# A graph layer on one core: the queue that loads the node tiles, and the place of the edge loads in SP's order

**Profile.** The page is one execution under the profiler, slowest core; times in us unless marked ns, Lnnn a source line. Parts: engine busy times, 40 slices in busy tenths (PEclk is TensorE's granted clock), DMA queues, the critical chain, the costliest instruction groups (busy, mean ns, idle before and its releaser), DMA issues.

```text
span 650.4 us, 16385 instructions
## 1 busy us (share of the span) xinstructions
PE 591.6 (91%) x3723; PEld 469.6 (72%) x3723; DVE 566.7 (87%) x1489; ACT 571.6 (88%) x1330; POOL 453.3 (70%) x596
## 2 busy tenths in 40 slices
PE   1049899998999989998999989999899999999997
PEld 0037778786787767877787868787687878777886
DVE  6578899997899969999699978999699999999974
ACT  0876799997999979997999989999799999999992
POOL 1668878777577876787588885887668878788310
PEclk9999999999999989999899989999899999999999
DMA  6474678787778868877777876787678788874224
GB/s 212 135 219 138 201 246 266 220 262 223 216 234 257 252 197 232 259 236 226 228 242 228 259 207 221 230 269 220 195 244 260 228 258 239 247 241 156 103 99 151
DMA packets 148369, 142.38 MB, mean 219 GB/s; under 512 B 55375, under 2 KB 93516, under 8 KB 148308
## 3 DMA queue, kind: packets, MB, share of 16 engines
q10 hardware_dynamic: 52338, 99.64, 46.2%
q1 hardware_dynamic: 86562, 22.85, 15.4%
q0 software_dynamic: 9408, 19.29, 10.0%
HBM read 90.51 MB, written 51.20 MB: 218 GB/s over the span
## 4 chain that ended last, share of the span: by engine, by line
PE 70%; DVE 9%; ACT 7%; DMA 5%; issue 5%; ACTq 2%; POOL 2%; DVEq 0%; SPq 0%; POOLq 0%
PE ps_o L956 22%; PE ps_u L945 21%; PE ps_h L938 12%; PE ps_h L930 10%; PE ps_o L952 5%; DMA xs_t<-in_x,pair_t 4%; ACT h_t L820 4%; DVE stats L488 2%; DVE sel L659 1%; ACT hT L833 1%; POOL z_t L437 1%; DVE o_t L675 1%; ACTq L314 1%; DVE m_lo L629 1%; ACT m_hi L828 1%
## 5 line engine op out<-in xcount | busy, mean ns | idle before, releaser
L423 POOL DMA_INDIRECT xs_t<-in_x,pair_t x294 | 287.4, 978 | 84.8 <-issue 66.4
L820 ACT ACTIVATE h_t<-x_t,nbias,rstd 128x128 f32<-128x128 f32 x784 | 321.4, 489 | 0.8 <-DVE nbias L600 0.5
L956 PEld LDWEIGHTS ps_o<-w_sb,uT 128*128 128x128 f32 x1568 | 209.6, 195 | 72.0 <-issue 65.9
L945 PE MATMUL ps_u<-hT,w_sb 128*128 128x512 f32 x392 | 207.5, 611 | 15.6 <-ACT hT L833 15.3
L437 POOL TENSOR_SCALAR z_t<-xs_t,rstd,nbias 128x128 f32<-128x128 f32 x282 | 162.8, 581 | 82.0 <-DVE nbias L600 60.9
L956 PE MATMUL ps_o<-w_sb,uT 128*128 128x128 f32 x1568 | 210.2, 278 | 0.0
L675 DVE TENSOR_TENSOR o_t<-ps_o,x_t 128x512 f32<-128x512 f32 x196 | 134.8, 688 | 51.4 <-PE ps_o L956 41.7
L488 DVE BATCH_NORM_STATS2 stats<-x_t 128x6 f32<-128x256 f32 x392 | 146.7, 416 | 0.0
L930 PE MATMUL ps_h<-ident,h_t 128*128 128x128 f32 x784 | 120.0, 276 | 19.9 <-issue 19.9
L838 ACT ACTIVATE uT<-ps_u,b_sb 128x512 f32<-128x512 f32 x196 | 132.8, 678 | 2.6 <-PE ps_u L945 2.6
L938 PE MATMUL ps_h<-sel,m_hi 128*128 128x344 f32 (+1 forms) x392 | 125.8, 335 | 10.2 <-DVE m_lo L629 10.2
(11 more groups left out here) (68 smaller groups left out, 160.5 us busy)
## 6 DMA issues: line engine op xcount, KB each, us to landing
out<-o_t ACTq DMA_DIRECT2D x97, 512.0 KB
x_t<-in_x ACTq DMA_DIRECT2D x91, 512.0 KB, 5.6
ea_t<-in_edge_attr SPq DMA_DIRECT2D x294, 64.0 KB
pair_t<-in_pairs SPq DMA_DIRECT2D x294, 1.0 KB
xs_t<-in_x,pair_t POOLq DMA_INDIRECT x294, 2.7
x_t<-in_x SPq DMA_DIRECT2D x6, 512.0 KB, 9.2
x_t<-in_x ACTq DMA_DIRECT2D x2, 256.0 KB
out<-o_t ACTq DMA_DIRECT2D x1, 256.0 KB
```

What stands on the lines that cost most here:

```text
L423: pool.indirect_dma_start(out=xs_t[:, p, w, :], out_offset=None, in_=x, in_offset=bass.IndirectOffsetOnAxis(ap=pair_t[:, p, w, 0:1], axis= ...
L820: last = sc.activation(h_t[:, c % H_SLOTS, j, :], x_t[:, c, j, :], ACT.Relu, bias=nbias[:, k, o + j:o + j + 1], scale=rstd[:, k, o + j:o + ...
L945: te.matmul(ps_u[c % 2][:], w1_sb[:], hT[:, c % 4, :], start=True, stop=True).then_inc(psu_ready, 1)
L956: last = te.matmul(ps[:, 128 * j:128 * j + 128], uT[:, c % 4, 128 * j:128 * j + 128], w2_sb[:], start=(j == 0 and not with_b2), stop=(j == ...
```

**Starting point.**

| | before |
|---|---|
| time, median of 3 (lowest to highest) | 655.42 us (651.14 to 655.49) |
| profiled execution: time, span | 652.18 us, 650.4 us |
| mean granted clock | 0.987 |
| TensorE busy (PE) | 591.6 us, 91% |
| ScalarE busy (ACT) | 571.6 us, 88% |
| VectorE busy (DVE) | 566.7 us, 87% |
| GpSimd busy (POOL) | 453.3 us, 70% |
| queue of ScalarE (q10) | 99.64 MB, 46.2% of 16 engines |
| queue of SP (q1) | 22.85 MB, 15.4% |
| queue of GpSimd (q0) | 19.29 MB, 10.0% |

**Reference program.**

```python
# x (100000, 128), src and dst (25000,) with dst sorted, edge_attr (25000, 128), all float32 or int32
h = jnp.maximum(_layernorm(x, axis=-1), 0.0)
msg = jax.nn.relu(h[src] + edge_attr)
agg = jax.ops.segment_sum(msg, dst, num_segments=x.shape[0])
t = (1.0 + eps) * h + agg
t = jax.nn.relu(t @ W1 + b1)
out = x + (t @ W2 + b2)
```

**Modification.** The node loads leave ScalarE's step and go into SP's step, behind the edge loads of the same step, with a wait for `o_ready` of their own. SP's edge loads (both kinds) are placed eight blocks further ahead in SP's program: those of the first eight blocks stand in front of the pipeline. The loads of blocks 12 to 23 of x, which ScalarE issued in its first twelve steps, are issued by SP in its first twelve steps. ROUNDS stays 7: the first round, a loop over six more, and the rest.

```diff
 STORE_LAG = 18
-ROUNDS = (N_BLOCKS - (U - STORE_LAG)) // U
+EDGE_LEAD = 8
+ROUNDS = (N_BLOCKS - EDGE_LEAD) // U
...
+            def edge_step(i, c, lag):
+                run(lambda i, c: at_least(sp, v_ready, pair_no(i, c) - UP + 1), i, c, lag)
+                run(lambda i, c: load_edges(i, c, pair_t, pairs, pair_loaded), i, c, lag)
+                run(lambda i, c: load_edges(i, c, ea_t, edge_attr, ea_loaded), i, c, lag + ATTR_LAG)
+
             def step(i, c):
                 if c % 2 == 0:
 
-                    run(lambda i, c: at_least(sp, v_ready, pair_no(i, c) - UP + 1), i, c)
-                    run(lambda i, c: load_edges(i, c, pair_t, pairs, pair_loaded), i, c)
-                    run(lambda i, c: load_edges(i, c, ea_t, edge_attr, ea_loaded), i, c, ATTR_LAG)
+                    edge_step(i, c, -EDGE_LEAD)
+                    if isinstance(i, int) and i == 0 and X_EARLY + c < U:
+                        load_x(sp, 0, X_EARLY + c)
+                    if not (isinstance(i, int) and i * U + c < STORE_LAG):
+                        run(lambda i, c: sp.wait_ge(o_ready, no(i, c) + 2), i, c, STORE_LAG)
+                        run(lambda i, c: load_x(sp, i, c), i, c, STORE_LAG - U)
...
             with sp.If(ordinary(sp) == 0):
-                pipeline(sp, step, ATTR_LAG)
+                for c in range(0, EDGE_LEAD, 2):
+                    edge_step(0, c, 0)
+                pipeline(sp, step, STORE_LAG)
...
             def step(i, c):
-                if isinstance(i, int) and i == 0 and c % 2 == 0 and X_EARLY + c < U:
-                    load_x(act, 0, X_EARLY + c)
                 if (c - STORE_LAG) % 2 == 0:
                     run(store, i, c, STORE_LAG)
-
-                    if not (isinstance(i, int) and i * U + c < STORE_LAG):
-                        run(lambda i, c: load_x(act, i, c), i, c, STORE_LAG - U)
                 run(copy_h, i, c, COPY_LAG)
```

**After the run.** Slower: a run takes 1.7% more time than it did.

The changed kernel takes 665.57 us (659.69 to 666.64, four runs) against 655.09 us before: a ratio of 1.0169, with a 95% interval of 1.0129 to 1.0209. It is slower, by 1.3 to 2.1%.

The account below looks back on a forecast made before the run. The prediction took TensorE to bound the kernel once the pipeline is full, at 2.94 us a block. It summed 655.4 + 3.5 (start) + 1 (SP's slips) - 2 (ScalarE's restarts) to about 658 us, range 649 to 670.

Parts of the forecast that it names:

- 5.4 of the 5.88 us, it fits barely; slips of a round cost perhaps 1 us in all: SP's loop: 4.6 us plus about 0.8 us for node load and wait, per two blocks; slips add perhaps 1 us.
- taking the node loads off ScalarE frees almost nothing; 2 us at most: ScalarE: DMA issues hide behind its pipeline in the steady stage; only loop restarts gain, 2 us at most.
- 2.93 us gap: ScalarE's loop restart at 307 us: load between store and gap, given 0.3 us in each of six rounds.
- strongest way to the other side: ScalarE's restart loses 1.5 us in six rounds, start slips only 1 us: about 647 us; faster by over 1%, 0.17.
- the later gathers slip by 3 to 4 us, +3.5 us at the start: Start: six node loads among SP's first edge loads, 3 us of issue and 512 KB ahead of pair_t, cost +3.5 us.

**Why the prediction's time nearly held and its reasons did not.**

The prediction was 658 us (range 649 to 670), with most of its chance on a change within 1%; the kernel came out 1.7% slower, inside the range. The measured outcome is the sum of two large terms, and the sum that gave 658 us had neither. That the time lay in the range was luck.

**The main cause of the slowdown: at every jump back of its loop SP stands still, and it has no slack left for that.** In the changed kernel SP executes nothing for 3.8 to 4.6 us after the jump and for about 1 us a little later, 25.75 us in five jumps. Whether it does so depends on where the loop lies in SP's program. With 60 idle instructions put in front, so that the same loop lies elsewhere and every transfer keeps its place, the changed kernel took 640.35 us in place of 665.57 us, and its instruction packets fell from 74 to 50. The same 60 instructions in the kernel with the move alone (node loads on SP, edge loads left in their old place) raised it from 638.78 to 660.93 us, and its packets from 49 to 75. As ratios to the kernel before measured beside each, that is 1.0169 to 0.9822 and 0.9793 to 1.0167: the stall costs 23 to 24 us. The stalled kernels have 25 packets more, five for each jump on average and 0.21 MB in all, which points to SP's own code being fetched again. The traces show no other sign of what SP waits for, so the dependence on the place is shown and the fetch is inferred.

The Trainium skill, page "Runtime: NRT & Kernel Launch", section "Instruction fetch mechanics", says that code comes in blocks of 16 KiB, or 256 instructions, that most engines hold two of them, and that a taken branch to a target outside these two has to fetch it before it goes on. What the runs show fits that: SP's body has by its records about 26 instructions for a pair, some 310 in all, so that it crosses one border or two by where it begins, and a shift of 60 can change which. The traces show neither the addresses nor the size of a block; the packets are of about 8 KB, and five of them, 41 KB, are no whole number of blocks of 16 KiB.

**The stall alone is not enough.** With one register read a pair fewer, the changed kernel kept 5 to 7 us at its jumps and its 74 packets and still took 640.47 us, because SP then needs about 5 us a pair and catches up. It takes both: a pair at 5.5 to 5.7 us, and a jump of 5 to 6 us.

**The step "5.4 of the 5.88 us, it fits barely; slips of a round cost perhaps 1 us in all": this is the step that failed on the slow side.** A pair was mis-sized a little (5.5 to 5.7 us measured). What failed is that the jump was left out. 12 pairs at about 5.55 us are 66.6 us, the stalls at the jump add some 5 us, and longer reads and issues the other 6 or so of the 77.5 us that SP's round takes. Shifted, without the stall, a round takes 73.0 us. Each step in isolation fitted, the round did not, and in place of 1 us it cost 23.

**The step "taking the node loads off ScalarE frees almost nothing; 2 us at most": wrong by far.** The move alone gives 652.84 - 638.78 = 14 us. For the steady stage the reading was right: in the middle of a round VectorE starts an `o_t` every 2.94 us in both kernels. The gain lies at the jump of the loop. Across it the same distance is 6.5 to 7.8 us before and 3.7 to 4.0 us with the move alone; over five jumps that is 34.7 against 19.4 us. At the third one, first before, then with the move alone:

```profile
305.98 0.69 DVE L675 TENSOR_TENSOR o_t<-ps_o,x_t 128x512 f32<-128x512 f32 x1
313.82 0.69 DVE L675 TENSOR_TENSOR o_t<-ps_o,x_t 128x512 f32<-128x512 f32 x1 [4.91 <-PE ps_o L956]
```

```profile
303.03 0.69 DVE L686 TENSOR_TENSOR o_t<-ps_o,x_t 128x512 f32<-128x512 f32 x1 [0.32 <-PE ps_o L962]
306.87 0.69 DVE L686 TENSOR_TENSOR o_t<-ps_o,x_t 128x512 f32<-128x512 f32 x1 [0.92 <-PE ps_o L962]
```

The prediction put the load in front of a 2.93 us gap of ScalarE and gave it 0.3 us. But that gap is the whole idle time before the activation at 309.16 us, and it holds the store (issued at 306.83), the load (307.41) and 1.17 us more in which ScalarE waits for nothing that the profile shows. From the store's issue to the activation it is 2.33 us. With the move alone that distance is 0.59 us (303.29 to 303.88):

```profile
303.29 0.41 ACTq L810 DMA_DIRECT2D out<-o_t  x1
303.88 0.60 ACT L844 ACTIVATE hT<-ps_h 128x512 f32<-128x512 f32 x1 [0.96 <-PE ps_h L944]
```

TensorE waits for that activation, and what it does next is slow when the wait was long. From the kernel before, the matmuls after 3.11 us of idle time and a window of 2 us there (the number before the last two is the granted clock); then the same from the kernel with the move alone:

```profile
309.88 1.97 PE L945 MATMUL ps_u<-hT,w_sb 128*128 128x512 f32 x2 [3.11 <-ACT hT L833]
310.00:312.00 2.00, 2.00 (x3) 0.77 (x4) 0.00 (x0) 2.00 (x6) 1.49 (x3) 0.51 0.92 304
```

```profile
304.61 1.12 PE L951 MATMUL ps_u<-hT,w_sb 128*128 128x512 f32 x2 [0.78 <-ACT hT L844]
303.00:307.00 4.00, 3.22 (x21) 2.46 (x20) 3.02 (x10) 3.12 (x8) 2.94 (x5) 1.00 0.90 292
```

A granted clock of 0.51 is the lower of TensorE's two levels, 1.2 GHz, and 1.00 the upper, 2.4 GHz. The clock in the 40 slices of the page falls to 8 tenths four times before and never with the move alone. With the edge loads ahead and the node loads still on ScalarE the stalls were all there (13.1 us in five waits of `hT` for "issue", 12.9 us before), and with the move alone 1.1 us were left.

Two things stay open. Why 0.7 to 1.2 us pass between that load and the activation was not tried. And not all of ScalarE's gap belongs to the load: with one register read a pair fewer, where ScalarE's code is that of the move alone, ScalarE stood for some 1.5 us at its jump, ahead of the store, in three of five rounds (7.0 us in three waits of `hT`), and the granted clock fell to 8 tenths four times. That kernel still took only 640.47 us.

The prediction's own strongest way to the other side was nearer to this half of the truth: 1.5 us in each of six rounds for the load and its wait, 9 us, and 647 us in all. That was a good size for ScalarE's side, and it lacked SP's stall.

**The step "the later gathers slip by 3 to 4 us, +3.5 us at the start": not seen.** The gather that had begun at 60.35 us began at 60.71 us, and TensorE entered its loop at 79.4 us against 80.8 us before. The six node loads did cost SP about 0.5 us each in issue, but the pairs' entries still came nearly in time: GpSimd's waits at 38 and 43 us were 0.98 and 1.56 us (1.18 and 1.48 before), and a new one at 59 us was 1.15 us.

**The sum.** As shares of the time before, the move took 2.1% (about 14 us), the stall at the jumps put on 3.5% (about 23 us), and the edge loads placed ahead alone did nothing (651.75 us, ratio 0.9983). That is +1.4%, about 9 us, and +1.7% was measured. The forecast of 658 us came near because two large terms of opposite sign, both missing from its sum, cancelled in large part.

**What to carry to other kernels.**

Before work is moved to a queue engine that "has time", add up its whole loop round, the jump included, and not only its step: here 12 pairs at about 5.55 us fitted and some 5 us at the jump did not. When an engine that has no slack shows microseconds of "issue" right behind its branch and the instruction packets rise (49 to 74), shift its code with a few idle instructions where it waits anyway, or shorten its loop; here that was worth 23 us, and such a stall can make an edit of the order look bad that by itself costs nothing. A comparison of two versions of a loop can be a comparison of where they lie in the code, so a shifted copy of each is a cheap control.

**What the runs showed of the hardware that was not expected.**

- A jump back costs SP 0.30 us in one place of its program and 3.8 to 4.6 us in another, with the same loop body; about 1 us more follows some instructions later. The slow jumps come with 25 more packets of instructions, five a jump on average.
- A register read of SP from SBUF took 675 ns for three registers, 472 ns for two and 273 ns for one: about 200 ns for each further register, so splitting a read costs little (745 ns for the two parts against 675). The same read right behind a jump took up to 2.7 us.
- The issue of a 512 KB node load took SP 0.38 us, hardly more than the 0.33 us of an edge load of 1 KB or 64 KB.
- After 3.11 us without work TensorE's granted clock was 0.51 (1.2 GHz) from 310 to 312 us in the kernel before. After 0.78 us without work, with the move alone, it was 1.00 (2.4 GHz).
